# Routing of four of six token blocks inside the attention's steps, in bank columns that the softmax leaves free

### Which function is being tuned?

```python
h = concat(patches @ W + b, text_embedding)            # (16, 177, 192)
# attention, 12 heads of 16
x = layernorm(h)
q, k, v = split(x @ w_qkv.T)
att = softmax(q @ k.T * SCALE)
att = softmax(att * mask)                              # a second softmax
h = h + (att @ v) @ w_out.T + b_out
# mixture of 8 experts, top 2
x = layernorm(h)
logits = gelu(x @ w1 + b1) @ w2 + b2
routing = softmax(logits); topv, topi = top_k(routing, 2)
sparse = topv / (sum(topv) + 1e-8)
z = gelu(x @ down_w[e] + down_b[e]); y = z @ up_w[e]   # each token in its 2 experts
h = h + layer_norm(x + sum_e(sparse * y)) * gamma + beta
```

### What was edited?

Four blocks of tokens are routed within the attention. Their tiles are taken one at a time at fixed steps: a tile's tokens, features and hidden layer each are put by TensorE into columns of banks 3 and 4 before that step's transposes of the second softmax, and ScalarE copies them out behind that step's exponentials. Statistics are taken in groups of two tiles; one Gelu, one set of logits, one choice of experts and one set of row numbers are made for each block; GpSimd scatters two tiles at every second step. The same `x2` is scattered for both experts, with its row numbers raised between, where before a second copy was loaded. The residual `h2b` of these four blocks is no longer copied from the first transpose: the tokens are transposed once more after the routing, and VectorE adds beta from the bank. The block of three tiles is now the fifth; its norm runs in the attention's last steps. The sixth is routed behind the attention. The experts' weights are loaded two chunks at a time and split by GpSimd in half chunks over the first steps.

```diff
+BLOCKS = ((0, 4), (4, 4), (8, 4), (12, 4), (16, 3), (19, 4))
+NQ = len(BLOCKS)
...
+EARLY_BLOCKS = 4
+EARLY_TILES = tiles_of(EARLY_BLOCKS).start
+GROUP = 2
+GROUP_AT = [24, 32, 42, 50, 60, 68, 78, 81]
+STATS_AT = {at + 2: g for g, at in enumerate(GROUP_AT)}
+NORMAL_AT = {at + 3: g for g, at in enumerate(GROUP_AT)}
+TOKENS_AT, FEATURES_AT, HIDDEN_AT = ({at + late + t: GROUP * g + t for g, at in enumerate(GROUP_AT) for t in range(GROUP)}
+                                     for late in (0, 5, 6))
+GELU_OF = [at + 7 for at in GROUP_AT[1::2]]
+LOGITS_OF = [at + 1 + at % 2 for at in GELU_OF]
+SCATTER_OF = [at + 7 for at in LOGITS_OF]
+SPLIT_AT = [6, 8, 10, 12, 18, 20, 22, 24, 30, 32, 34, 36, 42, 44, 46, 48]
+LATE_AT = 94
 
 
...
-        x2 = [sb(f"x2_{k}", [QT, QTILE, XW]) for k in range(TOPK)]
...
+        x2, o = carve(area_c, 0, [QT, QTILE, XW])
+        wd_raw, wd_1_raw = [None] * 2, [None] * 2
+        for u in range(2):
+            wd_raw[u], o = carve(area_c, o, [128, WCHUNK])
+            wd_1_raw[u], o = carve(area_c, o, [128, WCHUNK])
...
+        TILE_TOKENS = bank[4][:, 256:256 + C]
+        TILE_FEATURES = bank[4][0:CP, 256:256 + 2 * QT]
+        TILE_HIDDEN = bank[3][0:CP, 384:384 + QT]
...
-                weights(it - 1)
-                if last:
-                    weights(it)
...
+                if 2 * it < NWCHUNK:
+                    for chunk in range(2 * it, 2 * it + 2):
+                        sp.wait_ge(w_hi_done, 2 * (chunk - 1))
+                        sp.wait_ge(w_lo_done, 2 * (chunk - 1))
+                        weights(chunk)
...
-                load(x2[1][:, tiles, 1:XW], x2[0][:, tiles, 1:XW], x2_copied[n % 3])
+            sp.wait_ge(xn_done, NBLK + 2)
+            load(x2_again[:, :, 1:XW], x2[:, tiles_of(NQ - 1).start:QTILE, 1:XW], x2_copied)
 
...
+            def tile_tokens(t):
+
+                pe.wait_ge(h_added, batches_before(end_of(block_of(t))))
+                for c in range(2):
+                    tp(TILE_TOKENS[:, CP * c:CP * c + CP], hT[:, c, tokens_of(t)], ident[0:CP, 0:CP])
+
+            def tile_features(t):
+
+                pe.wait_ge(r_x2, t // GROUP + 1)
+                for c in range(2):
+                    tp(TILE_FEATURES[:, QT * c:QT * c + QT], x2[:, t, 1 + CP * c:1 + CP * c + CP], ident[:])
+
+            def tile_hidden(t):
+
+                for c in range(2):
+                    mm(TILE_HIDDEN, w1[:, c, :], xT_tile[t % GROUP][:, c, :], start=(c == 0), stop=(c == 1))
+
+            def router_logits(n):
+                pe.wait_ge(g1_done, n + 1)
+                wait(pe, logit_done, n)
+                o = logit_place(n)
+                for s in range(len(tiles_of(n))):
+                    last = mm(o[:, E * s:E * s + E], g1[:, QT * s:QT * s + QT], w2, start=True, stop=True)
+                last.then_inc(logit_mm, 1)
...
+            def residual_tokens(n):
+
+                if n == 1:
+                    pe.wait_ge(xt_act, 2)
+                    pe.wait_ge(xt_dve, 2)
                 else:
-                    pe.wait_ge(logit_done, n)
-                for s in range(len(tiles_of(n))):
...
+                    step = PER * it + k
+                    if step in TOKENS_AT:
+                        tile_tokens(TOKENS_AT[step])
+                    if step in FEATURES_AT:
+                        tile_features(FEATURES_AT[step])
+                    if step in HIDDEN_AT:
+                        tile_hidden(HIDDEN_AT[step])
...
+                    for n in range(EARLY_BLOCKS):
+                        if PER * it + 2 * g + 3 == LOGITS_OF[n]:
+                            router_logits(n)
+                        if PER * it + 2 * g + 3 == LOGITS_OF[n] + 4:
+                            positions(n)
...
+                    if PER * it + s == LATE_AT:
+                        late_norm_in(NQ - 2)
+                    if PER * it + s == LATE_AT + 3:
+                        late_norm_out(NQ - 2)
+                    if PER * it + s == LATE_AT + 4:
+                        late_hidden(NQ - 2)
+                    if PER * it + s == LATE_AT + 6:
+                        router_logits(NQ - 2)
...
-            second_norm_in(1)
-            for n in range(NQ):
-                router_hidden(n)
-                if n + 2 < NQ:
-                    second_norm_in(n + 2)
-                router_logits(n)
-                if n == 0:
-                    second_norm_out(1)
-                if n == NQ - 1:
-                    counts()
-                positions(n)
-                if n + 2 < NQ:
-                    second_norm_out(n + 2)
+            late_norm_in(NQ - 1)
+            positions(NQ - 2)
+            late_norm_out(NQ - 1)
+            late_hidden(NQ - 1)
+            pe.wait_ge(onorm_done, NPAIR // 2)
+            router_logits(NQ - 1)
+            counts()
+            positions(NQ - 1)
+            for n in range(EARLY_BLOCKS):
+                residual_tokens(n)
...
+            def tile_reads(step):
+
+                if step in TOKENS_AT:
+                    t = TOKENS_AT[step]
+                    wait(act, r_x2, t // GROUP)
+                    ins = fn(h_tile[:, t % GROUP, :], TILE_TOKENS, ACT.Copy)
+                if step in FEATURES_AT:
+                    t = FEATURES_AT[step]
+                    ins = fn(xT_tile[t % GROUP], TILE_FEATURES.rearrange("p (c n) -> p c n", c=2), ACT.Copy)
+                if step in HIDDEN_AT:
+                    t = HIDDEN_AT[step]
+                    wait(act, logit_mm, block_of(t))
+                    s = place_of(t)
+                    ins = fn(g1[:, QT * s:QT * s + QT], TILE_HIDDEN, ACT.Copy)
+                return ins
+
+            def block_hidden(n):
+
+                act.wait_ge(exp2_done, GELU_OF[n] + 1)
+                w = QT * len(tiles_of(n))
+                fn(g1[:, 0:w], g1[:, 0:w], ACT.Gelu, bias=b1).then_inc(g1_done, 1)
+
...
+            def group_statistics(g):
+
+                u = g % 2
+                dve.wait_ge(exp2_done, GROUP_AT[g] + GROUP)
+                for s in range(GROUP):
+                    ins = v.bn_stats(n2_stats[u][:, s, :], h_tile[:, s, :])
+                ins.then_inc(r_stat, 1)
+                dve.wait_ge(r_stat, g + 1)
+                for s in range(GROUP):
+                    ins = v.bn_aggr(n2_mv[u][:, s, :], n2_stats[u][:, s, :])
+                ins.then_inc(r_mv, 1)
+
+            def group_normalised(g):
+
+                u = g % 2
+                dve.wait_ge(r_rstd, g + 1)
+                if g == 0:
+                    dve.wait_ge(xn_tp, NBLK)
+                for s in range(GROUP):
+                    ins = v.tensor_scalar(x2[:, GROUP * g + s, 1:XW], h_tile[:, s, :], n2_mv[u][:, s, 0:1], n2_rstd[u][:, s:s + 1],
+                                          ALU.subtract, ALU.mult)
+                ins.then_inc(r_x2, 1)
+
+            def read_logits(n):
...
+            def routing(step):
+
+                if step in STATS_AT:
+                    group_statistics(STATS_AT[step])
+                if step in NORMAL_AT:
+                    group_normalised(NORMAL_AT[step])
+                for n, at in enumerate(LOGITS_OF):
+                    if step == at + 1:
+                        choose_best(n)
+                    if step == at + 2:
+                        choose_index(n)
+                    if step == at + 3:
+                        choose_experts(n)
+                    if step == at + 5:
+                        rows(n)
+                if step == LATE_AT + 1:
+                    late_statistics(NQ - 2)
+                if step == LATE_AT + 2:
+                    late_normalised(NQ - 2)
+                    residual(NQ - 2, 0)
+                if step == LATE_AT + 3:
+                    late_copied(NQ - 2)
...
+            for n in range(EARLY_BLOCKS):
+                dve.wait_ge(res_mm, n + 1)
+                residual(n, norm_bank(n))
...
+            def scatter(rows, k, t, done):
+                width = QT if t < QTILE - 1 else LAST
+                pool.indirect_dma_start(
+                    out=x_dram[:, :], out_offset=bass.IndirectOffsetOnAxis(ap=row_i[0:width, k, t:t + 1], axis=0),
+                    in_=rows[0:width], in_offset=None).then_inc(done, 16)
+
+            def second_ids(n):
+
+                tiles = tiles_of(n)
+                pool.wait_ge(first_scattered[n], 16 * len(tiles))
+                ids = x2[:, tiles.start:tiles.stop, 0]
+                g.tensor_tensor(ids, ids, shift_id.to_broadcast([QT, len(tiles)]), ALU.add).then_inc(bumped, 1)
+                pool.wait_ge(bumped, n + 1)
+
+            def scatters(n, turn):
+
+                tiles = list(tiles_of(n))
+                if turn == 0:
+                    pool.wait_ge(rows_done, n + 1)
+                    if n == 0:
+                        pool.wait_ge(id_done, 1)
+                if turn == 2:
+                    second_ids(n)
+                for t in tiles[GROUP * (turn % 2):GROUP * (turn % 2) + GROUP]:
```

(184 more changed lines are left out.)

413 lines of the change are left out of this document (175 added, 238 removed).

### Where does the old version spend its time?

How to read it: one execution, slowest core, us unless ns; L and a number is a source line. 1 busy time by engine, 2 the same in 40 slices (tenths; PEclk the granted TensorE clock), 3 DMA queues, 4 the chain that set the end, 5 groups by cost and what they waited for, 6 DMA issues and landing times.

```text
span 547.3 us, 12522 instructions
## 1 busy us (share of the span) xinstructions
PE 456.9 (83%) x4006; PEld 363.4 (66%) x4006; DVE 390.8 (71%) x1331; ACT 324.0 (59%) x1142; POOL 198.2 (36%) x248
## 2 busy tenths in 40 slices
PE   6969887999999999999999966545238999995593
PEld 3445445788787878787878753333128999995592
DVE  3375637888989899999999866564636787873077
ACT  0215557999898989898989631110117777753043
POOL 6023542111313121313132436776712666667000
PEclk9989996999999999999999996665559999999598
DMA  8502796993928374746720003222342444432822
GB/s 285 115 2 80 188 246 194 163 151 56 155 53 145 63 136 70 126 83 114 126 105 1 2 30 111 92 88 94 131 135 78 136 137 127 139 113 77 294 90 102
DMA packets 61108, 63.37 MB, mean 116 GB/s; under 512 B 8440, under 2 KB 56238, under 8 KB 60846
## 3 DMA queue, kind: packets, MB, share of 16 engines
q1 hardware_dynamic: 55476, 52.28, 41.7%
q0 software_dynamic: 5568, 10.30, 5.5%
HBM read 37.15 MB, written 20.79 MB: 106 GB/s over the span
## 4 chain that ended last, share of the span: by engine, by line
PE 51%; DVE 23%; issue 8%; POOL 5%; DVEq 4%; DMA 3%; ACT 3%; SPq 2%; POOLq 0%; ACTq 0%
PE bank L744 5%; PE bank L510 3%; DVE area_d L1185 3%; PE bank L703 3%; DVE x_lo L1379 3%; DVEq L1371 3%; PE bank L620 3%; PE bank L665 3%; PE bank L670 3%; PE bank L681 2%; PE bank L706 2%; PE bank L730 2%; PE bank L721 2%; PE bank L683 2%; PE bank L688 2%
## 5 line engine op out<-in xcount | busy, mean ns | idle before, releaser
L917 ACT ACTIVATE area_d<-bank,neg_max 128x177 f32<-128x177 f32 x288 | 117.2, 419 | 21.6 <-DVE neg_max L1168 19.1
L1185 DVE SCALAR_TENSOR_TENSOR area_d<-area_d,rsum,late 128x177 f32<-128x177 f32 x288 | 105.0, 419 | 0.2
L1509 POOL TENSOR_TENSOR rsum_rep<-rsum,one 128x256 f32<-128x256 f32 x48 | 29.4, 613 | 177.6 <-DVE rsum L1194 161.3
L1546 POOL DMA_INDIRECT y_tokens<-area_c,dest_i x60 | 57.6, 959 | 50.0 <-DVE area_c L1391 39.9
L917 ACT ACTIVATION_READ_ACCUMULATOR area_d<-bank,neg_max 128x1 f32 x288 | 61.3, 213 | 0.0
L1534 POOL DMA_INDIRECT x_slots<-x,row_i x46 | 47.2, 1026 | 20.8 <-issue 12.4
L924 ACT ACTIVATE area_d<-bank 128x369 f32<-128x369 f32 x96 | 46.0, 479 | 3.4 <-PE bank L688 2.7
L1173 DVE TENSOR_REDUCE neg_max<-bank 128x2 f32<-128x354 f32 x96 | 47.5, 495 | 0.0
L829 PE MATMUL bank<-w_up,area_c 128*128 x240 | 44.8, 330 | 0.4 <-ACT area_c L1000 0.4
L1372 DVE CAST slot_w<-wd 128x768 fp32r x30 | 28.6, 953 | 21.4 <-issue 17.3
L818 PE MATMUL bank<-x_hi,slot_w 128*128 128x256 f32 x180 | 42.4, 311 | 0.4 <-DVE x_lo L1379 0.4
(11 more groups left out here) (194 smaller groups left out, 1273.2 us busy)
## 6 DMA issues: line engine op xcount, KB each, us to landing
area_a<-qk_parts SPq DMA_DIRECT2D x64, 138.4 KB, 4.5
area_a<-qk_parts SPq DMA_DIRECT2D x64, 132.8 KB, 4.5
qk_parts<-area_b SPq DMA_DIRECT2D x18, 354.0 KB, 4.3
x_rows<-x_slots SPq DMA_DIRECT2D x30, 193.0 KB, 2.4
area_c<-y_tokens SPq DMA_DIRECT2D x8, 384.0 KB, 6.2
area_a<-in_x_patch SPq DMA_DIRECT2D x6, 392.0 KB, 4.9
hn_b<-area_h SPq DMA_DIRECT2D x16, 144.0 KB, 4.1
x<-x SPq DMA_DIRECT2D x5, 384.0 KB, 3.0
```

The source lines that it names most:

```text
L917: ins = fn(e1[k % 2][:, w, :], src[w], ACT.Exp, bias=neg_max[k % 2][:, w:w + 1], accum_out=sum1[k % 2][:, w:w + 1])
L1185: ins = v.scalar_tensor_tensor(out=att[k % 2][:, at:at + N], in0=e1[k % 2][:, w, :], scalar=rsum1[k % 2][:, w:w + 1], in1=mask[:], op0=ALU ...
L1546: pool.indirect_dma_start(out=y_dram[:, :], out_offset=bass.IndirectOffsetOnAxis(ap=dest_i[:, i, h:h + 1], axis=0), in_=y_slot[i % YBUF][: ...
```

### How fast was the old version?

| what | value |
|---|---|
| median of 3 runs | 549.07 us (549.06 to 550.26) |
| profiled execution: own time, span | 549.06 us, 547.3 us |
| TensorE busy | 456.9 us, 83% |
| VectorE busy | 390.8 us, 71% |
| ScalarE busy | 324.0 us, 59% |
| GpSimd busy | 198.2 us, 36% |

### Did it help?

The kernel now needs 1.8% more time.

The changed kernel takes 560.16 us (median of 4 runs, 557.35 to 560.98) against 549.29 us before: a ratio of 1.0185, 95% interval 1.0163 to 1.0207. It is slower by 1.9%, where 524 us was forecast.

What follows compares the result with a forecast made beforehand. The prediction took TensorE, VectorE and ScalarE to be near their limit in the attention, with a 93 us routing-only chain of waits behind it. Its sum was 549 - 51 + 26 = 524 us, range 513 to 540.

Steps and rivals of the forecast that it cites:

- The attention 26 us longer: In the attention: additions of 20 us TensorE, 26 VectorE and 28 ScalarE overlap in part, making it 26 us longer.
- The 28 us of ScalarE: In the attention, per routed block: copies about 4.5 us plus two table loads of 1.3 us, about 28 us in all.
- VectorE's slack: In the attention: 2.4 us free in 27 on VectorE; slack hides some 10 us of VectorE's and ScalarE's additions.
- TensorE's columns: In the attention: routing work of about 5 us a block at full clock, 20 us for four, not hidden by slack.
- 51 us removed: Between attention and first gathered rows: four of six blocks leave this stretch, 42 us instead of 93.
- The other side: In the attention: the three engines' additions follow one another, 74 us instead of 26, giving 572 us; slower had chance 0.05.

### Why was the prediction wrong?

The forecast was 524 us: 51 us less between the attention and the first gathered rows, 26 us more in the attention. The measured time is 36 us higher: the attention's steps got 53 us longer, 27 more than forecast, the way behind them 43 us shorter, 8 less than forecast, and some 2 us are outside both.

**The main cause.** The four Gelus between the exponentials of the attention make the changed kernel slower than before. With plain copies in their place it took 538.1 us, 22 us less than the 560.2 us of the change and 2.2% less than the kernel before (1.8 to 2.5% by the interval). About 12 us of these are the wait itself: a table load of 1.28 us, 0.72 us of Gelu, and another table load of 1.28 us, in which no exponential runs; each of the four steps is 3.1 us longer than it was. Some 10 us are TensorE's clock: it runs dry for about 2.1 us, its granted clock falls from 1.00 to 0.50, to 1.2 GHz, for 3 to 10 us, and as it has no room in this loop the next steps go at its pace (6.2 us instead of 2.5 in the worst). With 20 transposes of no use filling each of the first three waits, and nothing left out, the clock stayed at 1.00 and the kernel took 548.5 us, level with the 549.9 us of the kernel before on the same chip.

The Trainium skill ("TensorE: Matmul & The Clock Gate", Part 1, on the clock gate) says that the throttled state is the default and that activity releases it; the fillers bear that out here, where the work itself is of no use to anyone. The Trainium skill ("ScalarE: Activation LUTs", "What ACT_TABLE_LOAD costs") puts a load at about 1283 ns, as the trace has it (1.28 us), and a drain of about 1380 ns beside it; the trace doesn't show that drain, since the first load, the Gelu and the second load together take 3.3 us.

**The attention 26 us longer: the step that failed.** Its steps got 53 us longer. The forecast had additions of 20 us for TensorE, 26 for VectorE and 28 for ScalarE, and let them overlap. The 28 us of ScalarE were made of two unlike things. The 15 us of copies are short and spread out, and vanish: without them the kernel took only 3.8 us less. The table loads and Gelus, 13 us in four lumps, overlap with nothing, since every engine of the loop waits for the next exponential; a lump of 3.3 us in one step finds no room in a slack of 2.7 us that is spread over 27 us. And the clock's 10 us were in no term: the forecast used a clock of 1.00 for the attention since it had been that before.

**VectorE's slack.** The forecast hid some 10 us of VectorE's and ScalarE's additions in slack, beside what it let overlap. With TensorE's tiles, ScalarE's copies and the Gelus all left out, steps 10 to 94 were still 18.7 us longer than before. About 3 us of that are logits and the first steps with the weights' split, 2.5 us scatters and 2 us a fall of the clock that the changed kernel doesn't have at this place, so some 12 us are VectorE's (a difference, not measured by itself), of about 23 us that it works more in these steps of the changed kernel (204.4 us busy instead of 181.3). Some 11 us of VectorE's and 11 of ScalarE's copies are hidden, so for short pieces of work slack and overlap did about what the forecast wanted of them: with copies in place of the Gelus the steps were 30.9 us longer than before, near its 26. Where VectorE's work isn't hidden, it is paid for almost whole: VectorE works in order, what stands between two pieces of the softmax delays TensorE and ScalarE behind it, and a step with 1.8 us of new work on it became 1.5 us longer.

**TensorE's columns.** They were put at 20 us with nothing hidden. With the single tiles' part left out the kernel took 11.8 us less, of which 7 us are in the steps without Gelu or logits; logits and positions stayed, and a fall of the clock that the changed kernel does not have took back about 1 us. The direction was right and the size somewhat high.

**51 us removed: too much.** From the start of step 95 to the first gathered rows it is 43.3 us less (93.9 us, then 50.7). The forecast set 42 us for the last block against a way of 93 us that began at 311.95 us with what it called the last out-projection's transposes. Those are the first routed block's transposes; the attention's last steps go on behind them until 320.54 us. So 8.6 of the 93 us were the attention's own and had to stay. From the end of the attention's loop on, the way fell from 85.0 to 35.6 us, and 42 us for the last block was too much, if anything. What had no term is the fifth block: its norm, features, hidden layer and logits stand in the attention's last steps, where TensorE takes them in order before the sixth block's transposes. These last steps take 15.1 us instead of 8.9, 6.2 us more; the chain there has 5.2 us of the fifth block's matmuls, and the clock is at 0.50 for the last 9.5 us. No run left the fifth block out, so that the 6.2 us are all its own is read from the chain and not shown.

**The other side.** It named the additions following one another, 74 us, with 572 us. The measured 53 us lie about halfway between the 26 us of the forecast and that. That the softmax passes through three engines, so that a delay on one reaches the others, is right; that it would come from a lump on one engine and the clock behind it, it didn't see.

**What stays open.** The first twelve steps, in which the experts' weights are now loaded and split, are 1.3 to 2.3 us longer in the runs; no run tried the loads alone. In the changed kernel's trace TensorE waits 1.44 us in step 8 for GpSimd, which had waited for a load of these weights, and the clock then falls to 0.50 for 3.4 us; step 9 takes 3.77 us instead of 2.22. VectorE's part was not left out alone; its 12 us are what remains when the other parts are taken off.

### What carries over to other kernels?

Work that is moved into a saturated loop is not priced by its sum alone but by its longest piece: here 48 short copies (15 us in all) cost 4 us, and four Gelus that need other tables (13 us with their loads) cost 22. Look for a function change within a loop of exponentials first, and count with each wait it makes what TensorE's clock does afterwards; where such a wait can't be removed, a few useless transposes in it can be worth more than they cost (here they gave back 11.7 us). An engine's mean slack only takes up work at the places where it idles. And before a stretch is counted as removed, look at what else runs in it: here 8.6 us of it were the loop's own end.

### What was not expected of the hardware?

A wait of 2.1 us on TensorE, after 78 us at full clock, was enough to halve the granted clock for 10.2 us, even though TensorE was busy 9.89 of the following 10.3 us. 20 transposes of 0.12 us each into unused columns prevented it at all three places. And no single long wait is needed: with only VectorE's part of the tiles left, the clock fell for 6.8 us after 11 us in which TensorE was busy 8.75 us, with no gap over 1 us.
